# A decoder layer without the filler products between the steps of its last batch

### What does this kernel compute?

```python
x = x + retention(layernorm(x))                 # scores * decay, no softmax
q, k, v = ln(x) @ wq + bq, ctx @ wk + bk, ctx @ wv + bv
attn = softmax(causal(q @ k.T) / 16)            # 16 heads of 16
x = x + (attn @ v) @ wo + bo
logits = ln(x) @ gate_w.T                       # 16 experts
expert = argmax(softmax(logits))
place = cumsum(one_hot(expert)) - 1             # kept where place < 160
x = x + prob * (relu(tokens @ w1[expert]) @ w2[expert])
```

### What was edited?

The two calls of `stay_warm` in the loop over the steps go, with their tables of counts. The 60 products at the start and the 120 ahead of the experts stay; the wait for the last batch's maxima moves ahead of the 120.

```diff
-                if B * BANKS < T < (B + 1) * BANKS + LEAD + PE_VISITS[0]:
-
-                    pe.wait_ge(m_ok, B)
-                    stay_warm(WARM_TAIL)
                 if weighed_at(T):
                     b, k = weighed_at(T)
                     shifted(b, k // 3, k % 3)
                 if piece_at(T):
                     project(*piece_at(T))
                 for b, v in visits_at(T, PE_VISITS):
-                    if b == B - 1:
-                        pe.wait_ge(m_ok, B)
-                        stay_warm(WARM_VISITS[v])
                     visit(b, v)
...
+            pe.wait_ge(m_ok, B)
             stay_warm(WARM_SLOTS)
             turn_slots(0)
...
-WARM_VISITS = {0: 15, SECOND: 20, 1: 15, 2: 15, 3: 35, 4: 15, 5: 15}
-WARM_TAIL = 5
 WARM_SLOTS = 120
```

### What did one profiled run look like?

The page is one execution under the profiler, slowest core; times in us unless marked ns, Lnnn a source line. Parts: engine busy times, 40 slices in busy tenths (PEclk is TensorE's granted clock), DMA queues, the critical chain, the costliest instruction groups (busy, mean ns, idle before and its releaser), DMA issues.

```text
span 502.1 us, 8799 instructions
## 1 busy us (share of the span) xinstructions
PE 427.3 (85%) x3482; PEld 356.0 (71%) x3482; DVE 237.2 (47%) x627; ACT 149.6 (30%) x309; POOL 160.1 (32%) x236
## 2 busy tenths in 40 slices
PE   4999983979299787998289878889999999999992
PEld 4798572636176565657256656889999999999991
DVE  5679562677166964698367744321211311221220
ACT  1211520125075524654145544001212212121110
POOL 4536631045034732455134453210121121112112
PEclk9799997789789887999699999979999999999997
DMA  8910299439801991039701001359776876777100
GB/s 262 324 38 1 60 125 110 144 99 129 95 1 44 130 153 35 22 52 148 120 1 45 24 27 36 117 179 374 233 256 217 280 251 205 251 264 250 38 10 13
DMA packets 53112, 64.83 MB, mean 129 GB/s; under 512 B 5212, under 2 KB 47981, under 8 KB 53072
## 3 DMA queue, kind: packets, MB, share of 16 engines
q1 hardware_dynamic: 50080, 60.09, 49.8%
q0 software_dynamic: 2304, 3.85, 2.7%
q10 hardware_dynamic: 688, 0.33, 0.3%
HBM read 42.87 MB, written 9.51 MB: 104 GB/s over the span
## 4 chain that ended last, share of the span: by engine, by line
PE 51%; DVE 17%; DMA 15%; issue 5%; SPq 4%; POOL 4%; ACT 3%; DVEq 0%; POOLq 0%; ACTq 0%
PE bank L1231 10%; PE bank L1207 10%; DMA region_k<-parts 8%; SPq L307 4%; PE bank L1011 4%; DMA region_q<-slots 3%; DMA out_dram<-region_q 3%; PE bank L1097 3%; PE bank L1122 2%; PE bank L1110 2%; PE bank L1076 2%; PE bank L1042 2%; DVE mx L751 2%; PE bank L894 1%; PE bank L1017 1%
## 5 line engine op out<-in xcount | busy, mean ns | idle before, releaser
L439 POOL TENSOR_SCALAR_AFFINE_SELECT pT<-pT 128x256 f32<-128x256 f32 (+1 forms) x96 | 48.0, 512 | 80.8 <-ACT pT L558 80.1
L485 POOL DMA_INDIRECT out_dram<-region_q x32 | 29.1, 910 | 134.6 <-DVE region_q L871 129.7
L558 ACT ACTIVATE pT<-bank 128x512 f32<-128x512 f32 x96 | 55.7, 598 | 49.4 <-PE bank L1072 30.8
L862 DVE TENSOR_SCALAR region_q<-region_q 80x256 f32<-80x256 f32 x32 | 11.7, 406 | 104.1 <-DMA region_q<-slots 102.6
L504 ACT ACTIVATE region_q<-bank 128x320 f32<-128x320 f32 (+1 forms) x40 | 18.8, 469 | 103.1 <-PE bank L1231 63.6
L751 DVE TENSOR_REDUCE mx<-bank 128x2 f32<-128x512 f32 x64 | 42.8, 682 | 4.0 <-PE bank L1042 4.0
L747 DVE TENSOR_REDUCE mx<-bank 128x4 f32<-128x512 f32 x32 | 21.8, 683 | 40.6 <-PE bank L1033 40.5
L1030 PE MATMUL bank<-mask_b,ident_b 128*128 128x512 bf16 x32 | 13.4, 419 | 31.7 <-DMA region_k<-parts 31.7
L1231 PE MATMUL bank<-region_q,region_k 128*128 128x160 f32 x256 | 36.4, 301 | 0.0
L1207 PE MATMUL bank<-region_q,region_k 128*128 128x160 f32 x256 | 36.1, 299 | 0.0
L1207 PEld LDWEIGHTS bank<-region_q,region_k 128*128 128x128 f32 x256 | 35.2, 190 | 0.0
(11 more groups left out here) (156 smaller groups left out, 887.8 us busy)
## 6 DMA issues: line engine op xcount, KB each, us to landing
region_k<-in_L_ffn_w_dram SPq DMA_DIRECT2D x16, 1024.0 KB, 7.7
region_w<-in_L_ffn_w_dram SPq DMA_DIRECT2D x8, 1024.0 KB, 7.6
region_v<-in_L_ffn_w_dram SPq DMA_DIRECT2D x8, 1024.0 KB, 6.4
region_q<-parts SPq DMA_DIRECT2D x48, 128.0 KB, 5.2
region_k<-parts SPq DMA_DIRECT2D x48, 128.0 KB, 9.0
slots<-blank SPq DMA_DIRECT2D x1, 2600.0 KB, 14.5
region_q<-slots SPq DMA_DIRECT2D x16, 162.5 KB, 2.5
xs<-in_x_dram SPq DMA_DIRECT2D x4, 512.0 KB, 5.0
```

What stands on the lines that cost most here:

```text
L439: pool.affine_select(out=view, in_=view, compare_op=ALU.is_ge, fill=0.0, base=0, pattern=[[0, heads], [1, P]], channel_multiplier=-1).then ...
L485: pool.indirect_dma_start(out=out_rows, out_offset=bass.IndirectOffsetOnAxis(ap=xd[:, e % 3, j, D + 3:REC].bitcast(U32), axis=0), in_=yo[: ...
L558: act.activation(pT[:, n % 6, :], bank[2 + n % 2], ACT.Exp, scale=1.0 / D ** 0.5).then_inc(exp_ok, 1)
```

### What were the times without the change?

| what | value |
|---|---|
| median of 3 runs | 505.18 us (504.91 to 507.63) |
| span of the profiled execution | 502.1 us |
| TensorE busy (matmul) | 427.3 us, 85% |
| VectorE busy | 237.2 us, 47% |
| ScalarE busy | 149.6 us, 30% |
| GpSimd busy | 160.1 us, 32% |
| products of ones (line 894), all 400 | 30.5 us |
| mean granted TensorE clock | 0.932 |

### What happened to the run time?

The edit cost 1.4% of the run time.

The changed kernel took 511.99 us (median of 4 runs, 511.41 to 515.07) against 505.88 us for the kernel before in the same session (504.91 to 507.63): a ratio of 1.0137, 95% interval 1.0087 to 1.0188. It is slower: the medians lie 6.1 us apart, and the ratio puts the difference at about 6.9 us (0.0137 x 505.88). The two profiled executions have spans of 510.5 and 502.1 us, 8.4 us apart. The time of the changed kernel's execution was 1.7 us above its span (512.23 against 510.5); by that, as an estimate, the profiled execution of the kernel before took about 503.8 us, less than any of its four measured times. So differences between these two traces come out larger than the measured loss.

A forecast was written before the change was run, and what follows sets the result against it. From about 286 to 337 us a chain of short dependent steps across engines was taken to bound the kernel, not TensorE's throughput. Cost 2.4 less gain 1.1 made about 1.3 us slower: 506.5 us, 8 in 10 between 503.8 and 509.3.

The forecast's parts named there:

- the place of the first fall: Last batch's visits: TensorE's clock expected to fall near 316 us, ahead of the output projection, without the products.
- the groups of five: Products of ones around 300 us, ahead of the last batch's visits: taking them out was to gain 0.5 us.
- The case of an early fall: Clock falling already near 297 us: would give about 509 us; no chance of its own was stated.
- The price of the low clock in the last visits: From about 316 us: 2.4 us of cost, output projection 1.86 to up to 3.6, transposes about 0.3 each, two or three places.
- slow already: Gate products after 322 to 324 us: 1.55 us against 1.07 earlier, even with the products; no further cost was counted.
- The freed time: Between the last batch's two transposes: of 1.12 us of products only about 0.35 us comes free, as VectorE's quotient is awaited.
- the later steps: Steps after the last batch's two transposes: 0.3 us more of gain from products taken out.
- Hidden behind the trip through memory: Ahead of the experts: the 120 products take 8.43 us from a low clock again, at no cost to the chain.

### Why was the prediction wrong?

The prediction was 506.5 us, 0.3% slower, with a range up to 509.3. Measured were 511.99 us, a ratio of 1.0137 (1.0087 to 1.0188).

**The main cause: TensorE's clock falls without the products, in the profiled execution already at 291 us, and it stays low for most of the way to the experts.** Batches count from 0 here, so 7 is the last. Over 286 to 338 us the mean granted clock was 0.93 with the products and 0.61 without. The steps of TensorE on the chain then take about twice as long: the gate products of batch 6 took 1.89 us, not 1.07, and the last projection 3.79, not 1.86. On the chain of waits, from batch 5's projection to the end, the two traces differ by 8.55 us in all; the medians of the times differ by 6.1. With the 90 products in groups of five put back alone the clock held up to 312 us, the way up to batch 6's count products was that of the kernel before again (4.18 us shorter), and the kernel was 1.0058 (1.0011 to 1.0104) times the time before. With the 130 products ahead of the last batch's visits put back alone the last projection took 1.86 us again, and from batch 6's count products to the last batch's the loss of 3.74 us was gone (0.41 us less than before).

**The failed step is the place of the first fall.** The prediction said "I expect the clock to fall near 316 us, ahead of the output projection". It took the stretch from 286 to 312 us as safe, and counted the groups of five there as a gain of 0.5 us. But TensorE waits on the chain there too. In the trace of before it stood idle for 1.05 us, until the normalised rows came, at a clock of 1.00:

```profile
290.83 0.66 PE L1129 MATMUL bank<-cst,x3n 128*128 128x128 f32 x4 [1.05 <-DVE x3n L789]
```

That this clock rested on the groups of five the trace of before could not tell; putting them back showed it. Without them the stretch cost 3.37 us up to batch 6's projection and 0.81 us from there to its count products, 4.18 us where a gain of 0.5 stood in the sum. Two further traces without the groups of five, with the same code up to 312 us, had the fall at 295 and 299 us and lost 1.67 and 3.16 us on this way. The case of an early fall was named, "near 297 us", with 509 us as its price. The place was near, the price too low: 512 us was measured.

**The price of the low clock in the last visits was put too low.** The prediction gave 2.4 us, "up to 3.6" for the projection and 0.3 us for each of two or three transposes. The projection was near right: 3.79 us. The transposes cost another 0.47, 0.68, 0.50 and 0.47 us (1.10, 1.13, 1.13 and 1.13 us on the chain against 0.63, 0.45, 0.63 and 0.66), all four of them. The gate products of the last batch, called "slow already", lost another 0.35 us (1.55 to 1.90). Together that is 4.40 us where 2.4 stood.

**The freed time was right.** Of the 1.12 us of products between the two transposes, 0.32 came free (0.80 us of VectorE with its start stood in their place), as the prediction's 0.35 had it; the later steps gave 0.05, 0.15 and 0.16 us, near the 0.3 that was put down for them.

**"Hidden behind the trip through memory" failed by a little.** The 120 products took 9.65 us and not 8.43, because the clock was low for longer at their start. They ended 0.7 us after the rows were ready (346.05 against 345.36), where before they ended 0.6 us ahead of them; the stage grew by 0.54 us.

What stays open: putting back the products ahead of the last visits alone gave a ratio of 1.0169 (1.0073 to 1.0265), a middle above the changed kernel's own. Its one trace, of the fastest of four runs, puts 1.26 us of loss into the steps up to the last count products and 5.16 us behind them. About 2 us of the 5.16 are a write of the rows to the slots that took 4.37 us in place of 2.29. With 200 products ahead of the experts and the same products ahead of the visits the write took about 2.35 us (336.58 to 338.93), so the products ahead of the visits alone do not explain it; why it was slow was not tried. About 2 us more are the clock at the first expert: with the 200 its 32 first products took 4.62 us and not 6.38, and the way from its transposes to the end 165.15 us and not 167.47. How much of the loss the groups of five alone are worth is known only from single traces, 1.67 to 4.18 us, and from the times with their intervals.

### What carries over to other kernels?

Where TensorE works in short steps on a chain through other engines, price a removal of filler at both levels of the clock: the steps behind it take about twice as long, and the filler itself may cost only the few tenths of a microsecond by which it outlasts the wait it stands in. Begin the search for the fall at the first filler that goes, not at the sparsest stretch. Take more than one trace before you put a place or a price to the fall: here it moved by some 7 us between traces of the same code, more than the 5 us by which 15 products put back seemed to move it. Filler ahead of a wait on memory has to last as long as the wait at whichever clock it meets, neither 4 us less nor 3 us more.

### What was not expected of the hardware?

The clock fell with no long pause of TensorE. Ahead of the fall at 291 us in the changed kernel TensorE was busy for 1.53 us of 286 to 288 and 1.16 us of 288 to 290, and its longest wait from 286 us on was 1.05 us, for the normalised rows. In two other traces of the same code the clock was still at 1.00 behind the same wait of 1.05 us.

The same fall does not come at the same step each time. Three kernels without the groups of five, equal up to the last batch's first visit, had it inside 290 to 292, 294 to 296 and 298 to 300 us: 5.5, 9.1 and 12.4 us after the end of batch 5's projection (285.57, 285.90 and 286.75 us). The way from there to VectorE taking up the next batch's projection took 21.29, 19.60 and 20.44 us. The Trainium skill (TensorE: Matmul & The Clock Gate, section "What's actually happening") says that the monitor behind the gate does not start anew with the kernel, so that the point of change moves from run to run. The three traces agree that it moves, by about 7 us; why it moves no run here shows.

A fixed number of filler products is not a fixed time. The same 120 took 6.86 us where they began at full speed, 8.43 and 9.65 us where they began at the low clock, and 200 took 12.95.
